# Two-layer attention and expert kernel on 8 cores: strip sums for attention, PSUM homes by tile, six more heads taken whole

### What does this kernel compute?

```python
x = x + xattn0(layernorm(x), ctx)     # 16 heads of 8, rotary positions, softmax, output weights
x = x + experts(layernorm(x))         # product keys: per head and token
x = x + xattn1(layernorm(x), ctx)     # 16 heads, keys taken with stride 1, 2, 4, 8
x = x + int8_product(layernorm(x))    # rows rounded to +-127 of their largest, times rounded rhs

def experts(x):
    q = (rms_norm(x) * norm_w) @ wq                        # 8 heads x 2 x 128
    sim = einsum('bthpd,hkpd->pbthk', q, keys)             # 32 keys a side
    s1, s2 = top 16 of each side; final = top 16 of the sums s1 + s2
    hidden = gelu(x_norm . expert_down[final]) * relu(final_scores)
    return einsum('bthk,bthkd->btd', hidden, expert_up[final])
```

### What does the change do?

Attention A: the values of all heads are summed into one bank quarter that has the heads in four strips of 32 rows, four heads to a strip by their place; another quarter takes the denominators, by products with a matrix of ones, already spread over the same rows. VectorE divides the one by the other and writes the transposed heads, and the output product follows. The calls that copy, turn back and turn again are gone; the output weights are loaded in strips. Attention C does the same. A's four score products are one call. Each use of PSUM has a bank by tile (HOMES). Heads 3 and 7 of tiles 0 to 2 are whole too. SUMS_HELD goes from 11 to 10. GpSimd's clearing is cut into parts. The order of calls is new on all engines.

```diff
-SUMS_HELD, FLOORS_HELD, EXCESS_HELD = 11, 4, 3
+SUMS_HELD, FLOORS_HELD, EXCESS_HELD = 10, 4, 3
-WHOLE = ((3, 0), (3, 1), (3, 2), (3, 3), (3, 4), (3, 5), (3, 6), (3, 7))
+WHOLE = ((0, 3), (0, 7), (1, 3), (1, 7), (2, 3), (2, 7), (3, 0), (3, 1), (3, 2), (3, 3), (3, 4), (3, 5), (3, 6), (3, 7))
+HOMES = {
...
+    "values_a": "HGAC", "scores_a0": "AFGD", "scores_a1": "HGBA", "scores_a2": "CBFE", "scores_a3": "EEHH",
...
+    "out_c": "GDFG", "rows_d": "GCDC", "product_d": "CAEH",
+}
...
+        def heads_at(use, t):
+            return at(use, t)[:, 0:P], at(use, t)[:, P:2 * P]
...
+            by_strip = w_vo[:, 1, :].rearrange("(g j d) k -> j g d k", g=GROUPS, j=GROUP)
+            for j in range(GROUP):
+                sp.dma_start(wt[32 * j:32 * j + 32, WO0, :], by_strip[j])\
+                    .then_inc(S["w_o_in"], 16)
...
             def weigh_a(t, g, *free):
...
-                for j in range(GROUP):
-                    h = GROUP * g + j
-                    last = pe.matmul(heads_t_a_at[32 * j:32 * j + 32, g * P:(g + 1) * P], a_v[:, t, h, :],
-                                     a_pt[:, g, j * P:(j + 1) * P], start=True, stop=True)
+                values, shares = heads_at("heads_a", t)
+                for to, of, first in ((shares, a_ones[:, :], g == 0), (values, a_v[:, t, :], False)):
+                    for j in range(GROUP):
+                        at_j = P * g + 32 * j
+                        last = pe.matmul(to[32 * j:32 * j + 32, :], of[:, at_j:at_j + 32], a_pt[:, g, j * P:(j + 1) * P],
+                                         start=first, stop=(g == GROUPS - 1), skip_group_check=True)
                 last.then_inc(S["a_pv"], 1)
-            def turn_heads_a(t, *free):
...
-            def output_rows_a(t, *free):
...
-            def weigh_c(t, j, *free):
-                pe.wait_ge(S["c_pt_ready"], 2 * t + j + 1)
...
-                for i in range(2):
-                    g = 2 * j + i
-                    o = g * GROUP * VW
-                    pe.matmul(heads_c_at[:, o:o + VW], c_pt[:, j, 2 * i * P:(2 * i + 1) * P], c_va[:, t, g, :],
-                              start=True, stop=True)
-                    last = pe.matmul(heads_c_at[:, o + VW:o + GROUP * VW], c_pt[:, j, (2 * i + 1) * P:(2 * i + 2) * P],
-                                     c_vb[:, t, g, :, :], start=True, stop=True)
+            def weigh_c(t, *free):
+                pe.wait_ge(S["c_pt_ready"], 2 * t + 2)
...
+                values, shares = heads_at("heads_c", t)
+                for to in (shares, values):
+                    for i in range(2):
+                        for g in range(GROUPS):
+                            at_g = (2 * (g % 2) + i) * P
+                            last = pe.matmul(to[32 * g:32 * g + 32, :], c_v[:, t, i, g, :] if to is values else c_ones[:, i, :],
+                                             c_pt[:, g // 2, at_g:at_g + P], start=(to is shares and i == 0),
+                                             stop=(i == 1), skip_group_check=True)
...
-            def output_rows_c(t, *free):
...
             def heads_a(t):
...
-                dve.reciprocal(a_rec[:, t, :], by_head[:, :, DK]).then_inc(S["a_rec_ready"], 1)
+                dve.reciprocal(a_rec[:, t % 2, :], shares).then_inc(S["a_rec_ready"], 1)
                 dve.wait_ge(S["a_rec_ready"], t + 1)
-                dve.tensor_tensor(heads[:, t, :].rearrange("p (h d) -> p h d", d=DK), by_head[:, :, 0:DK],
-                                  a_rec[:, t, :].unsqueeze(2).to_broadcast([P, HEADS, DK]), ALU.mult)\
-                    .then_inc(S["a_o_ready"], 1)
+                dve.tensor_tensor(heads_t[:, t, :], values, a_rec[:, t % 2, :], ALU.mult).then_inc(S["a_ot_ready"], 1)
...
-            take_heads_a(0)
...
-            take_output_a(0)
...
-            experts(3, 7)
-            turn_c(2, 0)
-            feed_forward(3)
...
+            feed_forward(3, ("c_pt_ready", 4))
+            weigh_c(1)
+            output_c(1)
+            rows_c(3)
+            turn_c(2, 0)
+            rows_d(0)
+            queries_c(3, ("c_exp", 6))
...
+            warm(5, "E")
+            warm(1, "E")
+            weigh_c(2)
+            turn_c(3, 0)
+            turn_c(3, 1)
+            output_c(2)
+            weigh_c(3)
+            output_c(3)
```

More of the change, by code:

```diff
@@ L54 @@
 COLS = 5
+V_PITCH = P + DK
 C_ID, C_COS, C_SIN, C_MASK = 0, P, 3 * P, 5 * P
@@ L155, in build @@
         a_pt = sb("a_pt", [P, GROUPS, GROUP * P])
-        a_rec = sb("a_rec", [P, TILES, HEADS])
-        heads = sb("heads", [P, TILES, P])
+        a_rec = sb("a_rec", [P, 2, P])
+        c_rec = sb("c_rec", [P, 2, P])
         heads_t = sb("heads_t", [P, TILES, P])
@@ L182, in build, with at @@
         c_pt = sb("c_pt", [P, 2, 4 * P])
-        c_rec = sb("c_rec", [P, TILES, HEADS])
         d_s = sb("d_s", [P, TILES, 4])
[L187 to L223, removed]
+        banks = {name: bank("P" + name) for name in BANKS}
+        def at(use, t=0):
+            return banks[HOMES[use][t]]
+        def heads_at(use, t):
+            return at(use, t)[:, 0:P], at(use, t)[:, P:2 * P]
+        names = """ones_ready setup_pool a_placed c_placed const_in mask_in x_first x_rest ctx_first ctx_rest w_qk_in w_v_in w_o_in w_last_in router_in down_in up_in columns_in stored
         sim_done sim_copied sim_tr sim_ready rhs_scale rhs_ready rhs_tr rhs_copied bias_done bias_ready columns_ready
@@ L312, in turn_key_weights @@
                 for k in range(4):
-                    last = pe.transpose(turned_keys_at[:, k * P:(k + 1) * P], w_sim_t[:, k * P:(k + 1) * P], ident)
+                    last = pe.transpose(at("turned_keys")[:, k * P:(k + 1) * P], w_sim_t[:, k * P:(k + 1) * P], ident)
                 last.then_inc(S["sim_tr"], 1)
@@ L329, in turn_rhs @@
                 freed(free)
-                pe.transpose(rhs_at, rhs_r[:, :], ident).then_inc(S["rhs_tr"], 1)
+                pe.transpose(at("rhs")[:, 0:P], rhs_r[:, :], ident).then_inc(S["rhs_tr"], 1)
             def rows_a(t, *free):
@@ L335, in rows_a @@
                 freed(free)
-                pe.transpose(rows_a_at, rows[:, t, :], ident).then_inc(S["a_tr"], 1)
+                pe.transpose(at("rows_a", t)[:, 0:P], rows[:, t, :], ident).then_inc(S["a_tr"], 1)
             def project_a(t, *free):
@@ L364, in turn_a @@
                 for j in range(GROUP):
-                    last = pe.transpose(weights_a_at[t][g][:, j * P:(j + 1) * P], a_p[:, g, j * P:(j + 1) * P], ident)
+                    last = pe.transpose(at("weights_a" + str(g), t)[:, j * P:(j + 1) * P], a_p[:, g, j * P:(j + 1) * P], ident)
                 last.then_inc(S["a_ptr"], 1)
@@ L374, in weigh_a @@
                 pe.wait_ge(S["a_v_ready"], t + 1)
+                pe.wait_ge(S["a_placed"], 3)
                 freed(free)
-                for j in range(GROUP):
-                    h = GROUP * g + j
-                    last = pe.matmul(heads_t_a_at[32 * j:32 * j + 32, g * P:(g + 1) * P], a_v[:, t, h, :],
-                                     a_pt[:, g, j * P:(j + 1) * P], start=True, stop=True)
-                last.then_inc(S["a_pv"], 1)
-            def turn_heads_a(t, *free):
[L383 to L387, removed]
-            def output_rows_a(t, *free):
-                pe.wait_ge(S["a_o_ready"], t + 1)
-                freed(free)
-                pe.transpose(out_rows_a_at, heads[:, t, :], ident).then_inc(S["a_otr"], 1)
+                values, shares = heads_at("heads_a", t)
[4 more added lines that the diff above has]
+                                         start=first, stop=(g == GROUPS - 1), skip_group_check=True)
+                last.then_inc(S["a_pv"], 1)
             def output_a(t, *free):
                 x_arrived(pe, t)
+                pe.wait_ge(S["w_o_in"], 16 * GROUP)
                 freed(free)
-                pe.matmul(out_a_at, ident, a_x[:, t, :], start=True, stop=False)
+                pe.matmul(at("out_a", t)[:, 0:P], ident, a_x[:, t, :], start=True, stop=False)
                 pe.wait_ge(S["a_ot_ready"], t + 1)
-                pe.matmul(out_a_at, heads_t[:, t, :], wt[:, WO0, :], start=False, stop=True).then_inc(S["a_wo"], 1)
+                pe.matmul(at("out_a", t)[:, 0:P], heads_t[:, t, :], wt[:, WO0, :], start=False, stop=True).then_inc(S["a_wo"], 1)
             def rows_b(t, *free):
@@ L404, in rows_b @@
                 freed(free)
-                pe.transpose(rows_b_at, rows[:, t, :], ident).then_inc(S["b_tr"], 1)
+                pe.transpose(at("rows_b", t)[:, 0:P], rows[:, t, :], ident).then_inc(S["b_tr"], 1)
             def similarities(t, *free):
@@ L418, in hidden @@
                 for c in range(EC // 2 * half, EC // 2 * (half + 1)):
-                    last = pe.matmul(H[:, c * P:(c + 1) * P], down_t[:, c, :], rows_t[:, t, :], start=True, stop=True)
+                    last = pe.matmul(at("hidden" + str(half), t)[:, (c % 4) * P:(c % 4 + 1) * P], down_t[:, c, :], rows_t[:, t, :], start=True, stop=True)
```

(177 more changed lines are left out.)

682 lines of the change are left out of this document (272 added, 410 removed).

### What did one profiled run look like?

The page is one execution under the profiler, slowest core; times in us unless marked ns, Lnnn a source line. Parts: engine busy times, 40 slices in busy tenths (PEclk is TensorE's granted clock), DMA queues, the critical chain, the costliest instruction groups (busy, mean ns, idle before and its releaser), DMA issues.

```text
span 164.2 us, 3688 instructions; the slowest of 8 cores (159.1 to 164.2 us)
## 1 busy us (share of the span) xinstructions
PE 153.4 (93%) x1229; PEld 131.1 (80%) x1229; DVE 123.5 (75%) x472; ACT 106.5 (65%) x276; POOL 87.9 (54%) x105
## 2 busy tenths in 40 slices
PE   7797999999899998979999999999999999979992
PEld 7675567476799995469999987997999899659891
DVE  1069697999977886795999959999989995473240
ACT  0573977899999936697995467996463057465110
POOL 8146005099379999943999915999930001210010
PEclk9999999999999999759999999999999999855558
DMA  4999000000000000000000000000000000000010
GB/s 42 275 315 315 16 0 0 8 0 0 6 0 0 4 2 0 0 2 0 4 0 4 2 0 0 4 0 0 6 0 0 4 0 2 0 0 16 0 36 16
DMA packets 2466, 4.43 MB, mean 27 GB/s; under 512 B 400, under 2 KB 1680, under 8 KB 2320
## 3 DMA queue, kind: packets, MB, share of 16 engines
q1 hardware_dynamic: 2448, 4.20, 9.2%
HBM read 3.94 MB, written 0.26 MB: 26 GB/s over the span
## 4 chain that ended last, share of the span: by engine, by line
PE 55%; ACT 1%; DVE 1%; issue 1%; DVEq 0%; ACTq 0%
PE H L435 22%; PE B L452 4%; PE H L419 4%; PE SC L492 3%; PE M L513 3%; PE H L295 2%; PE M L511 2%; PE B L411 2%; PE H L528 1%; PE H L527 1%; PE SC L499 1%; PE PT L541 1%; PE H L499 1%; PE H L530 1%; PE PT L378 1%
## 5 line engine op out<-in xcount | busy, mean ns | idle before, releaser
L1144 POOL TENSOR_TENSOR b_sum<-b_sim 128x1024 f32<-128x1024 f32 x32 | 60.6, 1916 | 6.2 <-ACT b_sim L751 6.2
L435 PE MATMUL H<-const,b_floor 128*128 128x128 f32 x256 | 50.7, 274 | 0.0
L435 PE MATMUL H<-const,b_excess 128*128 128x128 f32 x192 | 42.8, 273 | 0.0
L435 PEld LDWEIGHTS H<-const,b_floor 128*128 128x128 f32 x256 | 34.1, 141 | 2.0 <-issue 1.8
L1417 DVE TENSOR_SCALAR b_floor<-b_sum,b_thr 128x1056 f32<-128x1056 f32 x24 | 31.9, 1366 | 1.7 <-POOL b_sum L1144 1.5
L851 ACT ACTIVATE b_excess<-b_sum,b_below 128x1024 f32<-128x1024 f32 x24 | 27.5, 1173 | 2.0 <-DVE b_below L1408 1.4
L435 PEld LDWEIGHTS H<-const,b_excess 128*128 128x128 f32 x192 | 27.0, 141 | 0.0
L1119 POOL TENSOR_TENSOR rstd<-variance,neghalf 128x1 f32<-128x1 f32 x16 | 9.2, 573 | 18.2 <-ACT variance L780 17.3
L1116 POOL TENSOR_TENSOR variance<-mean_var,epsilon 128x1 f32<-128x1 f32 x12 | 2.3, 192 | 27.1 <-DVE mean_var L1298 27.0
L894 ACT ACTIVATE c_p<-SC,c_nmax 128x128 f32<-128x128 f32 (+3 forms) x56 | 12.1, 339 | 6.7 <-DVE c_nmax L1449 6.6
L295 PE MATMUL H<-ones 128*128 128x128 f32 x68 | 13.2, 360 | 1.0 <-POOL ones L1083 1.0
(11 more groups left out here) (187 smaller groups left out, 324.9 us busy)
## 6 DMA issues: line engine op xcount, KB each, us to landing
router_then_late<-router_dram SPq DMA_DIRECT2D x1, 1280.0 KB, 8.5
down_t<-down_dram SPq DMA_DIRECT2D x1, 512.0 KB, 10.4
up_sb<-up_dram SPq DMA_DIRECT2D x1, 512.0 KB, 11.2
wt<-w_last_dram SPq DMA_DIRECT2D x1, 320.0 KB, 9.0
const<-table_dram SPq DMA_DIRECT2D x1, 258.0 KB, 4.2
wt<-w_qk_dram SPq DMA_DIRECT2D x1, 256.0 KB, 3.7
out_dram<-router_then_late SPq DMA_DIRECT2D x4, 64.0 KB, 1.6
a_x<-x_dram SPq DMA_DIRECT2D x1, 192.0 KB, 4.5
```

The costliest lines, as they stand in the source:

```text
L435: last = pe.matmul(H[:, c * P:(c + 1) * P], of[:, c * P:(c + 1) * P], ident, start=(h == 0 and c % 4 == 0 and i == 0), stop=(h == EH - 1 a ...
L1144: pool.tensor_tensor(b_sum[:, n % SUMS_HELD, 0:NKEY, 0:NKEY], b_sim[:, t, 2 * h, :].unsqueeze(2).to_broadcast([P, NKEY, NKEY]), b_sim[:, t ...
```

### What were the times without the change?

| | |
|---|---|
| time, median of 3 runs | 165.99 us (165.04 to 166.07) |
| profiled execution, own time | 165.99 us |
| its span, slowest core (of 159.1 to 164.2) | 164.2 us |
| TensorE busy | 153.4 us, 93% |
| VectorE busy | 123.5 us, 75% |
| ScalarE busy | 106.5 us, 65% |
| GpSimd busy | 87.9 us, 54% |
| mean granted TensorE clock, cores | 0.924 to 0.965 |

### Did it help?

The kernel now needs 3.2% less time.

The kernel after took 160.16 us (159.92 to 160.71), the one before 165.51 us beside it: a ratio of 0.968, with a 95% interval of 0.963 to 0.973. The forecast was 160.0 us.

A forecast was written before the change was run, and what follows sets the result against it. TensorE was taken to bound the middle, the last two tiles' chain the end. TensorE's -7.6 us, partly returning as waits, and near 1 us in the last tile made 6 us off 166: likeliest 160.0 us, range 156.5 to 164.3.

The forecast's parts named there:

- TensorE bounds the middle, so 5.2 us of transposes less there are gained.: Middle, 20 to 145 us: TensorE nearly always busy; six more heads without second part drop 6 x 8 transposes, -5.2 us.
- VectorE loses 0.5 us and gains a little by wider reciprocals.: VectorE, whole kernel: only 0.5 us less work, a little gained by 128-wide reciprocals; it becomes the next bound in the middle.
- C's weighing: 3.4 us a tile at half clock becomes 2.1, or 1.1 at full.: Attention C on TensorE: eight products a tile become sixteen strip products of 32 records, about -3.9 us over four tiles.
- TensorE loses 7.6 us, ScalarE 11.8.: Sums of work taken off the two engines; ScalarE's hides well, some of TensorE's 7.6 us comes back as waits.
- In the last tile a transpose and a copy go, near 1 us.: Last tile, end of the kernel: a transpose and a copy with two handovers go, near 1 us.
- the way to the other side: New order opens waits, TensorE idles, its granted clock falls, gain is eaten: 168.5 us; slower by over 1% 0.09.
- C's strips at half clock: Attention C's weighing on TensorE at half clock: 3.4 us a tile becomes 2.1 with strip products.
- the last handovers: Last tile: two handovers that go with a transpose and a copy, near 1 us in all.

### Why was the prediction right in the sum and wrong in most of its steps?

The forecast was 160.0 us and the kernel took 160.16, but the time came from elsewhere, and that the total fits is luck. The main cause of the 5.3 us is the tail behind the last expert product: on the slowest cores it fell from 27.3 to 19.9 us, while everything ahead of it came 1.2 us later (138.1 against 136.9 us). On the median core the tail fell from 27.2 to 20.0: 4.0 us by the second attention's strips (23.2 in the old order), and 2.7 by products of ones that keep TensorE's clock up (22.7 us without them). Ahead of the tail, a fall of the clock near 45 us goes with the loss of what the change saves there.

**"TensorE bounds the middle, so 5.2 us of transposes less there are gained."** Not in the measured time, and the largest miss. With the six heads in two parts again the new kernel took 160.44 us against 160.16. With the six heads whole in the old order the kernel took 172.19 us against 165.98. VectorE's busy time differs by 5.4 us between whole and parts in the new kernel (138.1 and 132.7), TensorE's by 2.6 (140.8 and 143.4). The forecast read "busy 20 of 20 us" of TensorE as the bound, and gave VectorE at 18.7 of 20 us only "some" of the gain back. Yet the step is not wrong everywhere: on the cores whose clock stood at 1.00 throughout, the new kernel took 155.9 to 156.2 us with the heads in parts and 150.9 and 151.0 with them whole, so there the 5 us came. Only 2 of 32 core spans of the kernel after were of that kind; the other 30 were 156.1 to 158.8 us, and on the median core whole heads brought 1.6. What failed is that the sum held the clock of the middle for given.

**"VectorE loses 0.5 us and gains a little by wider reciprocals."** Wrong in sign and size: 123.5 us became 138.1. A reciprocal of 128 x 128 takes 0.96 us and one of 128 x 16 took 0.25, eight times +5.7 in all. A whole head was priced at 1.28 us from tile 3, where GpSimd's sums are over; beside those sums the six took 13.4 us, 2.23 each, where a floor takes 1.36. And two small operations waited 5.6 us more for GpSimd. The Trainium skill, "SBUF — State Buffer", section "Who interferes with whom", says that a VectorE instruction with two SBUF inputs contends with a GpSimd instruction that reads SBUF, that one in a two-port mode contends with GpSimd as well, and that whichever issues first holds the shared ports for its whole instruction. The trace agrees: an operation of 128 x 1 took 1.74 us and ended with GpSimd's sum, and the floor in one piece between two such waits took 1.37 as ever.

One of these late operations also costs TensorE. Near 44 us it stands idle 2.20 us for heads that VectorE divides late, and behind that the granted clock falls (0.79 in 45 to 50 us on the slowest core). With copies in the place of the eight reciprocals (the division left out) this wait was 0.19 us, the clock did not fall there, and the kernel took 148.36 us, with the last expert product 9.2 us earlier. The copies save 5.3 us of VectorE, and against the two cores of the kernel after that kept full clock the gain is 4.5 us; the rest goes with the clock. No run separates the two, and whether TensorE or VectorE bounds the middle at full clock stays open, since work taken from either shortened it.

**"C's weighing: 3.4 us a tile at half clock becomes 2.1, or 1.1 at full."** The price was right: 32 strip records took 1.05 us at full clock. A's, priced at 2.1 us for 64 records, took 1.93. With C's strips alone in the old order the tail of the median core fell from 27.2 to 23.2 us. But the measured time fell by 1.4 us only (164.59), and with both attentions in strips by nothing (166.27 against 166.02), since the granted clock still fell to 0.50 and the slowest core paid for it.

**"TensorE loses 7.6 us, ScalarE 11.8."** ScalarE lost 11.1. TensorE lost 12.6 of busy time; records at half clock weigh more in it (16 strip records 1.08 us, 0.62 at full), and the kernel before ran its last 15 us so.

**"In the last tile a transpose and a copy go, near 1 us."** Too small by far for what the tail would give: -7.4 us. The sum had no term for the clock and none for the order.

**The clock, named only as the way to the other side.** In the tail its return made most of the measured gain. The kernel before ran 145 to 160 us at a granted clock of 0.50 to 0.53; the tail of the kernel after holds 1.00 up to 155 us. Ten products of ones that now stand where TensorE would idle are worth 3.7 us: without them the clock fell to 0.50 and the time was 163.84 us. The old tail had such products too, but nine of them ran at half clock for 3.1 us on the chain that ended last. The Trainium skill, "TensorE: Matmul & The Clock Gate", section "What's actually happening", gives the two levels of 1.2 and 2.4 GHz and ties them to how busy TensorE has been; the trace agrees, the clock fell behind a wait of 1.26 us in a stretch of thinner work. In the middle what the forecast feared did happen: behind the wait of 2.20 us the clock fell, and the cores on which it fell took near 6 us more than the two on which it did not.

**What remains.** Strips in the old order, 166.27 us; with the new order, banks and A's scores in one call, 160.44; with the six heads whole too, 160.16. In the measured time the new order with its banks carries 5.8 us, and the products of ones hold 3.7 of the kernel after's gain. Order and banks were not run apart, so how the rest divides is open. These are differences of the slowest core. The median core went from 162.1 us to 159.1 with the strips, to 158.4 with the order and to 156.8 with the whole heads: most of what the order brings is that no core loses its clock in the tail.

The total came out because two misses offset each other. The forecast of -6 us had at most 3.6 of them behind the last expert product (2.6 for C's strips at half clock, 1 for the last handovers) and 2.4 ahead of it. The tail gave 7.4, 3.8 more; ahead of it 1.2 us were lost, a miss of 3.6.

### To carry to other kernels

A fully busy engine is a bound whose relief can be spent only if the next one has room and the clock holds: price the added work of the neighbour by the operation's new shape, and take its duration from a stretch in which the same engines run beside it. Read a change's worth by milestones (here the last expert product) before trusting a total. In a latency-bound tail, first look at the granted clock of every core: with 8 cores, the one that loses it sets the time, and cheap products placed exactly in the waits can be worth more than the work taken away. Compare the spans of cores at the same clock too: two cores in 32 showed here that this change has near 6 us more in it.

### What did the runs show of the hardware?

- VectorE's reciprocal costs by the column: 0.25 us for 16 columns and 0.956 us for 128, so (0.956 - 0.252) / 112 = 6.3 ns a column, where VectorE's product of two operands of 128 x 128 took 0.29 us in all.
- Small VectorE operations beside GpSimd's 1.9 us sums took up to 1.77 us (128 x 8) and 1.87 us (128 x 1), against 0.16 and 0.15 us elsewhere; a whole head up to 2.93 us against 1.28. Not every operation waits: the `TENSOR_SCALAR` of 128 x 1056 took 1.35 to 1.38 us in all cases.
- The clock of the same program differed by core: behind the last expert product the kernel before took 24.6 us on core 6 (mean clock 0.965) and 28.6 us on core 0 (0.937). In the kernel after, 30 of 32 core spans were 156.1 to 158.8 us (mean clock 0.965 to 0.989) and two 150.9 and 151.0 (1.00 and 0.999).
- The granted clock fell behind single waits of TensorE of 2.20 us (0.79 in 45 to 50 us of the kernel after) and of 1.26 us (0.60 in 145 to 150 us, without the products of ones). With the first wait at 0.19 us it stayed at 1.00.
